# GpSimd's order, the opening and the bookkeeping of the routing in a fused attention and mixture-of-experts kernel

**Profile.** The page is one execution under the profiler, slowest core; times in us unless marked ns, Lnnn a source line. Parts: engine busy times, 40 slices in busy tenths (PEclk is TensorE's granted clock), DMA queues, the critical chain, the costliest instruction groups (busy, mean ns, idle before and its releaser), DMA issues.

```text
span 365.3 us, 10044 instructions
## 1 busy us (share of the span) xinstructions
PE 320.7 (88%) x2109; PEld 247.4 (68%) x2110; DVE 272.4 (75%) x1050; ACT 261.6 (72%) x737; POOL 216.1 (59%) x269
## 2 busy tenths in 40 slices
PE   0798989699999999999988689999999988989950
PEld 0564555466666666666555578999998977979940
DVE  5679999578888888888564557776656967887874
ACT  1158888589999999998855546777777766767740
POOL 1524231756666766665676407777776666776770
PEclk9989999989999999999997889999999999999995
DMA  7769811122676699621222355656667778777643
GB/s 249 182 196 314 274 30 31 47 75 89 200 218 209 185 302 273 184 88 60 76 75 91 100 152 151 200 179 190 198 208 261 232 250 260 250 233 226 206 141 120
DMA packets 46214, 63.97 MB, mean 175 GB/s; under 512 B 9683, under 2 KB 36702, under 8 KB 46176
## 3 DMA queue, kind: packets, MB, share of 16 engines
q1 hardware_dynamic: 38544, 46.47, 43.2%
q0 software_dynamic: 7632, 17.07, 13.4%
HBM read 37.93 MB, written 27.53 MB: 179 GB/s over the span
## 4 chain that ended last, share of the span: by engine, by line
PE 63%; issue 12%; DVE 8%; POOL 8%; DMA 6%; ACT 2%; POOLq 1%; SPq 0%; DVEq 0%; ACTq 0%
PE ps L666 14%; PE ps L532 8%; PE ps L555 6%; PE ps L542 6%; PE ps L660 5%; PE ps L507 4%; POOL slots L1251 4%; PE ps L687 3%; PE ps L564 3%; PE ps L684 3%; PE ps L672 3%; PE ps L685 3%; DMA results<-probs,dest 2%; DMA cst<-const 2%; DVE qrow L771 2%
## 5 line engine op out<-in xcount | busy, mean ns | idle before, releaser
L1300 POOL DMA_INDIRECT results<-probs,dest x95 | 100.6, 1059 | 49.7 <-issue 26.2
L771 DVE TENSOR_REDUCE qrow<-ps 128x4 fp32r<-128x512 f32 x128 | 87.1, 685 | 17.9 <-PE ps L532 17.1
L1251 POOL DMA_INDIRECT slots<-slotrow,pos x64 | 64.7, 1011 | 36.5 <-issue 21.5
L1102 ACT ACTIVATE probs<-ps 128x512 f32<-128x512 f32 x128 | 74.8, 598 | 9.8 <-PE ps L542 8.7
L666 PE MATMUL ps<-guw,probs 128*128 (+1 forms) x380 | 78.1, 329 | 0.0
L532 PE MATMUL ps<-scoring 128*128 128x512 f32 x128 | 60.7, 474 | 5.6 <-DVE qrow L771 4.8
L666 PEld LDWEIGHTS ps<-guw,probs 128*128 128x128 f32 x380 | 59.9, 191 | 0.1
L542 PE MATMUL ps<-scoring 128*128 128x512 f32 x128 | 51.7, 406 | 0.1
L532 PEld LDWEIGHTS ps<-scoring 128*128 128x128 f32 x128 | 24.6, 193 | 37.0 <-DVE qrow L771 24.8
L1018 DVE TENSOR_TENSOR probs<-probs,ps 128x96 f32<-128x96 f32 x95 | 24.1, 253 | 31.1 <-ACT probs L1183 28.2
L1189 ACT COPY probs<-ps 128x256 f32<-128x256 f32 x95 | 35.4, 373 | 13.8 <-PE ps L687 8.6
(11 more groups left out here) (119 smaller groups left out, 619.1 us busy)
## 6 DMA issues: line engine op xcount, KB each, us to landing
krows<-slots SPq DMA_DIRECT2D x95, 132.0 KB
qrow<-results SPq DMA_DIRECT2D x15, 512.0 KB, 4.1
guw<-gate_up SPq DMA_DIRECT2D x16, 384.0 KB
slots<-cst SPq DMA_DIRECT2D x4, 1056.0 KB, 9.9
dw<-down SPq DMA_DIRECT2D x8, 384.0 KB
krows<-ctx_k SPq DMA_DIRECT2D x4, 512.0 KB, 4.7
x<-x_in_dram SPq DMA_DIRECT2D x4, 512.0 KB, 5.0
xn<-x_by_group SPq DMA_DIRECT2D x16, 128.0 KB, 2.9
```

What stands on the lines that cost most here:

```text
L771: nc.vector.reduce_max(qrow[:, b.slot, q, g, :, 3, 0], max_ps[u % 2].rearrange("p (j t) -> p j t", t=S), AX).then_inc(max_taken, 1)
L1102: nc.scalar.activation(probs[:, h, :], exp_ps[h % 2], ACT.Exp, scale=SCALE).then_inc(exp_taken, 1)
L1251: nc.gpsimd.indirect_dma_start(slots, bass.IndirectOffsetOnAxis(pos[:, b.slot, k:k + 1], 0), slotrow[:, b.slot, :], None).then_inc(scatter ...
L1300: nc.gpsimd.indirect_dma_start(results, bass.IndirectOffsetOnAxis(dest[:, t.slot:t.slot + 1], 0), yout[:, t.slot, :], None, bounds_check=N ...
```

**Old kernel.**

| | before |
|---|---|
| median of 3 runs | 365.33 us (363.32 to 365.61) |
| profiled execution: its time, its span | 367.11 us, 365.3 us |
| mean granted TensorE clock | 0.964 |
| busy: TensorE, VectorE, ScalarE, GpSimd | 320.7, 272.4, 261.6, 216.1 us |
| TensorE and VectorE busy from 100 to 140 us | 40.00 and 33.74 us of 40 |

**Reference program.**

```python
x = x + attention(layernorm(x), ctx_512, ctx_512)     # x [16, 128, 256] fp32, ctx [16, 128, 64]
#   32 query heads of 8 numbers, 8 key/value heads, softmax over 128 keys
h = layernorm(x)
logits = h @ router_w.T                               # 32 experts
rw, sel = top_k(softmax(logits), 4); rw = rw / rw.sum()
x = x + sum(rw_e * ((silu(h @ gate_e.T) * (h @ up_e.T)) @ down_e.T))   # I = 96, for the chosen e
```

**Patch.**

- Opening: VectorE takes the statistics of the first four entries ahead of waiting for the constants; GpSimd takes their seeds first; the first key diagonal is written by VectorE instead of by DMA.
- GpSimd's turn: the seeds of a later chunk's norm stand behind the addition of the attention, and `name_rows` stands at the end of the turn, one turn earlier for its entry.
- Ranks: five more bfloat16 matmuls over a running sum kept by VectorE replace the fp32 matmul over the row of counts.
- The four largest logits and the experts' numbers are kept by VectorE instead of ScalarE.
- The last entry's results are loaded half by SyncE's queue and half by ScalarE's.

```diff
...
         identr = sb("identr", [P, P], F32R)
         reached = sb("reached", [P, P], BF16)
+        every = sb("every", [P, P], BF16)
+        regions = sb("regions", [P, E], BF16)
+        sofar = sb("sofar", [P, TOP_K, E], BF16)
         x2 = sb("x2", [P, B, H])
...
         at = sb("at", [P, TOP_K, E])
         pos = sb("pos", [P, UNROLL, TOP_K], U32)
-        hist = sb("hist", [1, B + 1, E])
+        hist = sb("hist", [1, B, E])

...
         zeroed_v, zeroed_p = sem("zeroed_v"), sem("zeroed_p")
         krows_v = Steps(sem("krows_v"), "high low rows")
+        first_low = sem("first_low")
         kdiag_in = [sem(f"kdiag_in{r}") for r in range(UNROLL)]
...
         choose_v = Steps(sem("choose_v"), "top idx hot")
         tops_kept = sem("tops_kept")
-        rank_done = sem("rank_done")
+        rank_done, counted = sem("rank_done"), sem("counted")
         hist_kept = sem("hist_kept")
...

         block = stack.enter_context(nc.Block())
-        zero, one, end = Idx(0, 0), Idx(0, 1), Idx(0, B - 1)
+        zero, end = Idx(0, 0), Idx(0, B - 1)

...
             sp.dma_start(ctx[:, :, :], ctx_rows.rearrange("b t c -> t b c")).then_inc(ctx_in, 16)
             load_keys(1)
-            sp.wait_ge(zeroed_v, 1)
-            diagonal(Idx(0, 0))
             load_query_rows(Idx(0, 2))
...
                         alone(sp)
                 if b.k == B - 1:
-                    for k in range(TOP_K):
+                    for k in range(TOP_K // 2):
                         sp.dma_start(res[:, b.slot, k, :], res_v[b.k, :, k * H:(k + 1) * H]).then_inc(last_in[k], 16)
...
                 if live(b.plus(-1)):
                     pe.wait_ge(hist_kept, b.times(1))
+                    pe.wait_ge(counted, b.times(1))
+                else:
+                    pe.wait_ge(zeroed_v, 8)
                 for k in range(TOP_K):
                     nc.tensor.matmul(rank_ps, reached[:, :], hot[:, b.k % 2, k, :], start=k == 0, stop=False)
-                nc.tensor.matmul(rank_ps, ones[0:1, :], hist[0:1, b.one(), :].rearrange("p o e -> p (o e)"),
-                                 start=False, stop=True).then_inc(rank_done, 1)
+                for k in range(TOP_K):
+                    nc.tensor.matmul(rank_ps, every[:, :], sofar[:, k, :], start=False, stop=False)
+                nc.tensor.matmul(rank_ps, every[:, :], regions[:, :], start=False, stop=True).then_inc(rank_done, 1)

...
                         keep_busy(BUSY_AT[(b.k, u)], max_ps[0])

-            pe.wait_ge(zeroed_v, 5)
+            pe.wait_ge(zeroed_v, 4)
             keep_busy(BUSY_FIRST, pv_ps)
...
             pe.wait_ge(hist_kept, B)
             pe.wait_ge(sums_copied, NQ * B)
-            nc.tensor.matmul(ps[:, 6, :], ones[0:1, :], hist[0:1, 1:B + 1, :].rearrange("p b e -> p (b e)"),
+            nc.tensor.matmul(ps[:, 6, :], ones[0:1, :], hist[0:1, :, :].rearrange("p b e -> p (b e)"),
                              start=True, stop=True).then_inc(hist_t, 1)
...
             def join_parts(c):

-                raw = chunk_keys(c)
+                done = 0 if c else NQ * S
+                raw = chunk_keys(c)[:, done:]
                 dve.wait_ge(krows_v.sem, krows_v.at("low", Idx(0, c)))
-                nc.vector.scalar_tensor_tensor(raw.bitcast(F32R), khigh[:, :].bitcast(F32), cst[:, C_SPLIT:C_SPLIT + 1], raw,
+                nc.vector.scalar_tensor_tensor(raw.bitcast(F32R), khigh[:, done:].bitcast(F32), cst[:, C_SPLIT:C_SPLIT + 1], raw,
                                                ALU.mult, ALU.add).then_inc(krows_v.sem, 1)
+
+            def first_diagonal():
+
+                dve.wait_ge(first_low, 1)
+                dve.wait_ge(zeroed_v, 1)
+                for j in range(QUAD):
+                    rows = slice(32 * j, 32 * j + 32)
+                    high = khigh[rows, 0:NQ * S].bitcast(F32).rearrange("p (q t) -> p q t", q=NQ)
+                    nc.vector.scalar_tensor_tensor(kdiag[rows, 0, :, j, :], high, cst[rows, C_SPLIT:C_SPLIT + 1], krows[rows, 0, :, :],
+                                                   ALU.mult, ALU.add).then_inc(kdiag_in[0], 16)

...
                     if live(b.plus(-2)):
                         alone(dve)
-                        dve.wait_ge(place_v.sem, place_v.at("at", b.plus(-2)))
+                        dve.wait_ge(counted, b.times(1, -1))
                     sel = topidx[:, b.k % 2, 0:TOP_K].unsqueeze(2).broadcast_to([P, TOP_K, E])
                     nc.vector.tensor_tensor(hot[:, b.k % 2, :, :], sel, iota.unsqueeze(1).broadcast_to([P, TOP_K, E]),
                                             ALU.is_equal).then_inc(inc, 1)
+
+            def keep_top(b):
+
+                dve.wait_ge(choose_v.sem, choose_v.at("idx", b))
+                if not b.first:
+                    alone(dve)
+                    dve.wait_ge(scattered[b.slot], b.turns(16 * TOP_K))
+                nc.vector.tensor_copy(row_of(tops, b), top[:, b.k % 2, 0:TOP_K]).then_inc(tops_kept, 1)
+                nc.vector.tensor_copy(slotrow[:, b.slot, H:H + TOP_K], topidx[:, b.k % 2, 0:TOP_K]).then_inc(tops_kept, 1)

...
                     with nc.allow_low_precision(reason="one term isn't zero, and it is a whole number"):
                         nc.vector.reduce_sum(pos[:, b.slot, :], at[:, :, :], AX).then_inc(place_v.sem, 1)
+
+            def count(b):
+
+                dve.wait_ge(rank_done, b.times(1, 1))
+                if live(b.plus(-1)):
+                    alone(dve)
+                    dve.wait_ge(counted, b.times(1))
+                nc.vector.tensor_tensor(sofar[:, :, :], sofar[:, :, :], hot[:, b.k % 2, :, :], ALU.add).then_inc(counted, 1)

...
                     if u == 2:
                         do(places, b3, "pos")
+                        do(count, b3)
                     if u == 4:
...
                         do(choose, b2, "idx")
                         do(choose, b2, "hot")
+                        do(keep_top, b2)

             high_keys(0)
+            for name in norm1_v.names[:-4]:
+                norm1(0, name)
             dve.wait_ge(const_in, 16)
             nc.vector.tensor_copy(identr[:, :], ident).then_inc(zeroed_v, 1)
+            for name in norm1_v.names[-4:]:
+                norm1(0, name)
+            first_diagonal()
+            join_parts(0)
             nc.vector.tensor_copy(reached[:, :], cst[:, C_REACHED:C_REACHED + P]).then_inc(zeroed_v, 1)
-            nc.vector.tensor_copy(hist[0:1, 0, :], cst[0:1, C_START:C_START + E]).then_inc(zeroed_v, 1)
-            dve.wait_ge(zeroed_v, 6)
-            for name in norm1_v.names:
-                if name == "sq":
-                    join_parts(0)
-                norm1(0, name)
+            nc.vector.memset(every[:, :], 1.0).then_inc(zeroed_v, 1)
+            nc.vector.memset(sofar[:, :, :], 0.0).then_inc(zeroed_v, 1)
+            nc.vector.tensor_copy(regions[:, :], cst[:, C_START:C_START + E]).then_inc(zeroed_v, 1)
+            dve.wait_ge(zeroed_v, 8)
             for name in norm1_v.names[:-4]:
...
                 nc.scalar.copy(xnt[:, :, :].rearrange("p c n -> p (c n)"), xnt_ps).then_inc(xnt_copied, 1)

-            def keep_top(b):
-
-                act.wait_ge(choose_v.sem, choose_v.at("idx", b))
-                alone(act)
-                nc.scalar.copy(row_of(tops, b), top[:, b.k % 2, 0:TOP_K]).then_inc(tops_kept, 1)
-                nc.scalar.copy(slotrow[:, b.slot, H:H + TOP_K], topidx[:, b.k % 2, 0:TOP_K]).then_inc(tops_kept, 1)
-
             def down_weights_high(k):
...

                 act.wait_ge(place_v.sem, place_v.at("at", b))
-                nc.scalar.copy(hist[0:1, b.plus(1).one(), :].rearrange("p o e -> p (o e)"), rank_ps[0:1, :]).then_inc(hist_kept, 1)
+                nc.scalar.copy(hist[0:1, b.one(), :].rearrange("p o e -> p (o e)"), rank_ps[0:1, :]).then_inc(hist_kept, 1)

...
                     if u == 1:
                         do(copy_qexp, b, 1)
-                        do(keep_top, b.plus(-3))
                     if u == 2:
...
             experts(act, expert_turn)

+            for k in range(PAGES - RING, PAGES):
+                t = Idx(0, k, RING)
+                act.wait_ge(y_out[t.slot], t.turns(16, 16))
+                alone(act)
+            act.wait_ge(summed, TOP_K * (B - UNROLL))
+            alone(act)
+            last = results.rearrange("(b s k) h -> b s (k h)", s=S, k=TOP_K)[B - 1]
+            for k in range(TOP_K // 2, TOP_K):
+                act.dma_start(res[:, end.slot, k, :], last[:, k * H:(k + 1) * H]).then_inc(last_in[k], 16)
+
         @block.gpsimd
...

                 pool.wait_ge(krows_v.sem, krows_v.at("high", Idx(0, c)))
-                raw = chunk_keys(c)
-                nc.gpsimd.tensor_scalar(raw, raw, cst[:, C_SPLIT + 1:C_SPLIT + 2], cst[:, C_SPLIT + 2:C_SPLIT + 3],
-                                        ALU.mult, ALU.add).then_inc(krows_v.sem, 1)
```

(23 more changed lines are left out.)

**Predicted.** Attention turns were taken as bound by TensorE, except at three places where it waits for GpSimd's order. The terms 3 + 5 + 0.5 + 2 - 0.5 = 10 us less gave 355 us, range 351 to 359.5.

**Effect.** Change in run time: -2.5%.

| | before | after |
|---|---|---|
| median | 365.61 us (363.32 to 367.58, 5 runs) | 357.19 us (356.95 to 358.88, 5 runs) |
| profiled execution: its time, its span | 367.11 us, 365.3 us | 358.88 us, 357.0 us |
| mean granted TensorE clock | 0.964 | 0.968 |
| TensorE, VectorE, ScalarE, GpSimd busy | 320.7, 272.4, 261.6, 216.1 us | 318.1, 279.7, 259.1, 213.7 us |

The ratio of after to before is 0.9746, with a 95% interval of 0.9709 to 0.9783: 8.4 us less by the medians, against 10 in the forecast sum (355 us, 351 to 359.5).

The account below looks back on a forecast made before the run.

Parts of the forecast that it names:

- Opening: Start of the kernel: first queries ready before the 16 warming matmuls end, winning the 2.14 us gap and some slower clock: 3 us.
- 0.5 in turn 0: First attention turn: the second chunk's keys go ahead of the seed on GpSimd, 0.5 us less.
- Turn 3: Attention turn where GpSimd waits 6.79 us for the last chunk's variance before adding entry 2; hold up to 6.1, counted 5 us.
- Drain: End of attention, GpSimd's last scatters: two or three gaps of 0.91 us behind naming rows go, less the naming: 2 us.
- Bookkeeping: Routed turns: ranks cost TensorE about the same; kept logits and running sum load VectorE, which has room; 0.5 us lost in all.
- The split last load: End of the kernel: the split load hides behind four dependent sums, 0 us.
- The strongest way to the other side: VectorE's additions delay some 13 routed turns 1 us each, its diagonal cancels the opening gain: about 371 us; slower over 1%: 0.02.

**Why the forecast held, and which term was wrong.**

The kernel went from 365.6 to 357.2 us, ratio 0.9746 (0.9709 to 0.9783). The forecast was 355 us from a sum of 10 us less. **The main cause of the gain is the order of GpSimd's and VectorE's lists at three places where TensorE waited.** Undone one at a time in the changed kernel, the opening cost 3.5 us (360.7 us), the place of the later seeds 2.2 us (359.4 us) and the place of `name_rows` 2.9 us (360.1 us), 8.6 us of the 9.3 us between the changed kernel and the kernel before in those runs. The intervals of these ratios are half a per cent either way, 1.8 us, so the times alone do not carry the split. The traces agree with it: at the first output matmul of the pages these three kernels stand 3.1, 1.9 and 3.0 us behind the changed one, together 7.9 us of the 8.75 us that the kernel before stands behind.

- **Opening, forecast 3 us, and 0.5 in turn 0: measured 3.1 us together.** The step was that the first queries would be ready before the 16 warming matmuls end, so that the 2.14 us gap goes, with some of a slower clock behind. The first transposes moved from 17.95 to 14.89 us, right behind the warming matmuls, and the scores behind them took 0.40 us a matmul, at a granted clock of 1.00 from 16 to 24 us, where the kernel before has matmuls of 0.63 us at 0.81 and 0.77. The lead at entry 1 was 3.1 us; with the old opening put back, 3.1 us were missing there and 3.0 still at entry 14. (That kernel also has the constants for the new ranks ahead of its statistics, which costs it 0.7 us, so the opening alone is worth nearer 2.4 us.) The move of the second chunk's keys ahead of the seed in turn 0 gave 0.7 us of entry 0 when made alone in the kernel before, and 0.55 us were missing when it was undone in the changed one. The lead at entry 1 is no more than that of the transposes, since the new diagonal took back what the clock and turn 0 gave: written by VectorE, it stands ahead of the first maximum, and the scores wait 1.13 us for it. With this diagonal put back on a DMA the stretch from the first transposes to the second division of entry 0 was 1.3 us shorter (22.45 against 23.75 us), and that division came 0.6 us sooner, in one trace of each.

- **Turn 3, forecast 5 us: measured 2.6 us. This is the term that was mis-sized.** The mechanism is as forecast: GpSimd waited for the last chunk's variance ahead of an addition that VectorE and then TensorE needed. Moving the seeds alone in the kernel before took 3.6 us out of these two turns. But the forecast compared their 25.5 us with two ordinary turns of 9.7 us, 19.4 us. Without the hold they still took 21.8 us. What fills them is read from the trace of the changed kernel and not from a run without it: the norm of the last chunk stands there, and from 54 to 62 us VectorE is busy 7.96 of 8 us and TensorE 6.89. The excess above ordinary turns that nobody could win was 2.4 us, and the forecast took off 1.1. Of the remaining 3.6 us the new work on VectorE took back 0.6 (22.84 us against 22.23 us with the old bookkeeping); the last 0.4 us between 22.23 and 21.84 us is not accounted for.

- **Drain, forecast 2 us: measured 1.8 us to the last landing, and 1.2 us more at the first pages.** The step was that each of the last entries pays a gap behind the naming of its own rows. A scatter that waits for that naming starts 0.91 us behind it, one that follows a scatter 0.30 us. With `name_rows` in its old place the stretch from the division of entry 14 to the last landing is 27.0 us as before, and 25.2 us without. The gaps gave 1.3 to 1.4 us of this; the other 0.45 us are a shorter landing of the last scatter (2.42 against 2.87 us), whose cause is open. The forecast put nothing for what followed: with the first page sooner, TensorE idles 0.71 us instead of 2.95 us behind the matmuls that keep it busy, and its first four gate and up matmuls take 0.92 us instead of 1.56. This made up part of what turn 3 lacked.

- **Bookkeeping, forecast 0.5 us lost: 0.6 us in the two full turns, 1.0 us in all by the traces.** With the old ranks and with ScalarE keeping the logits the kernel took 356.8 us, the same time within the interval, and its first output matmul came 1.0 us sooner: 0.2 by entry 0, 0.6 in the two turns, 0.2 in the ten behind. The five bfloat16 matmuls are cheaper than the fp32 one (0.24 us against 0.53 us for all ranks of a turn), and yet ten ordinary turns took 93.5 us before, 93.7 after and 93.5 with the old ranks. The forecast called these turns bound by TensorE, whose matmuls were busy 40.00 of 40 us before. That share did not mean that its work alone set the turn, as 0.29 us less of it a turn, beside more work on VectorE, brought nothing: the weight loads of the scores waited 8.6 us for VectorE's maxima from 87 to 181 us before, and 10.4 us in as long a stretch after. The Trainium skill's page "Perfetto Trace Analysis", section "Identifying the Most-Contended Engine", says that the busy share of matmuls is no good measure of how near TensorE is to its limit; these runs agree, with those numbers. What sets the ordinary turn stays open.

- **The split last load, forecast 0: between 349.70 us, its issue, and the end of the span 7.3 us pass, against 7.9 us before.** The two kernels that load it by one queue show 7.9 us each, the six that split it 7.1 to 7.8 us. The piece on the chain that ended last takes 3.04 us instead of 2.29, and the end comes sooner behind the last sum. No run takes the split out alone, and why the end is nearer stays open.

The sum by the traces is 3.1 + 2.6 + 1.8 + 1.2 = 8.7 us (the cost of the bookkeeping lies within these terms), and the spans differ by 8.3. So the total came nearer to the 8.4 us of the medians than its terms did, and that is luck: what the forecast had named gave 7.5 us of its 10, and the 1.2 us at the first pages, which no term named, made up half of the rest. The strongest way to the other side had two parts. That VectorE's added operations would delay each routed turn by 1 us did not happen: they cost 1.0 us in all. That the diagonal by VectorE would hold up the maxima did, by 1.13 us, but it did not take the whole gain of the opening.

**What to carry to other kernels.**

A long turn that shows a hold is to be compared with the same turn without the hold, and not with an ordinary one: look at what else fills the engines there before the whole excess is counted. In a list that runs in order, put what has to wait behind what others wait for, and put small preparations a turn earlier, so that what needs them does not stand right behind them. Two gains on one wait can overlap: in turn 3 the place of the seeds was worth 3.6 us in the kernel before and 1.6 us in the changed one. When a wait of a few microseconds on TensorE goes, look at the granted clock behind it too, since the wait may have been paid twice.

**What the runs showed of the hardware.**

- **The clock after short idle times.** Behind a wait of 2.54 us of the scores for VectorE's maximum, from 67.8 to 70.4 us, the granted clock was 0.88 and then 0.69 in the next two stretches of 4 us, a mix of the levels of 2.4 and 1.2 GHz; with the seeds put back in the changed kernel the longest wait at the same place was 1.53 us, and it stayed at 1.00. At the first pages, 2.95 us of idle time (before) and 2.10 us (`name_rows` in its old place) were followed by gate and up matmuls of 1.56 and 1.65 us for four, with granted clocks of 0.70 from 208 to 212 us and 0.57 from 204 to 208 us; 0.71 us (after) and 1.36 us (diagonal by DMA) were followed by 0.92 us, at 1.00. The Trainium skill's page "TensorE: Matmul & The Clock Gate", section "Part 1: The HAM clock gate", says that the array is throttled by default and activity releases it; the traces agree in that the clock fell behind idle time and came back under load, to 1.00 from 78 to 82 us.
- **An indirect DMA behind a GpSimd copy that it waits for** starts 0.91 to 0.92 us after the copy ends (before: at 187.76, 194.29 and 200.19 us). Behind a copy for another entry, which it does not wait for, it starts 0.17 to 0.18 us after (after: at 171.22, 178.50 and 184.81 us), and 0.30 us after another indirect DMA. So the gap belongs to the wait and not to the copy.
